# Images through DRAM written once and read several times, keys by batch, cross values behind the maxima

### Which function is being tuned?

```python
# self-attention: 16 heads of 8, relative distance clipped to +-32
Q, K, V = (x @ Wq.T), (x @ Wk.T), (x @ Wv.T)          # each (B, S, H, dk)
rel_idx = jnp.clip(pos[None, :] - pos[:, None], -MAX_REL, MAX_REL) + MAX_REL
scores = jnp.einsum('bihd,bjhd->bhij', Q, K) * inv_sqrt_dk
scores = scores + jnp.einsum('bihd,ijd->bhij', Q, rel_k_emb[rel_idx]) * inv_sqrt_dk
attn = jax.nn.softmax(scores, axis=-1)
ctx = jnp.einsum('bhij,bjhd->bihd', attn, V) + jnp.einsum('bhij,ijd->bihd', attn, rel_v_emb[rel_idx])
x = layernorm(x + (ctx.reshape(B, S, D) @ Wo.T + b_o))
# cross-attention: one head of 128, keys and values from the context, mask, softmax
x = layernorm(x + cross_attention(x, context, mask))
# network 128 -> 512 -> 512 -> 512 -> 128 with ternary weights and row scales
h = silu(tlin(x, w1)) * tlin(x, w2); h = gelu(tlin(h, h1)); h = gelu(tlin(h, h2))
x = layernorm(x + tlin(h, w3))
```

### What was edited?

The DRAM tensors hold three parts and not six slots; the reads repeat a part where two slots hold it, and the order of the parts over the slots changes with it. The keys' stack is laid out by batch: each batch is written and read by itself, batch 0 is issued by ScalarE. GpSimd fills the whole pattern under the keys. The cross values' projection moves behind the first loop into a pair of PSUM banks of the rotation, its copy and its bias with it. VectorE cuts the table before the second queries and forms the far terms before the last cut. The context stays in a buffer of its own, and the build takes a smaller scratch for dynamic transfers. Core of the diff:

```diff
-Q_PART = (0, 1, 0, 1, 0, 2)
-K_PART = (1, 1, 2, 0, 0, 0)
+Q_PART = (0, 0, 1, 1, 0, 2)
+K_PART = (1, 0, 1, 0, 2, 0)
+K_IMAGE = (2, 1, 0)
...
-PAIRS = [("rel", n) for n in range(2 * REL_GROUPS)]
+PAIRS = [("rel", n) for n in range(2 * REL_GROUPS)] + [("xv", 0)]
...
+        ctx_sb = sb("ctx_sb", [P, TOK])
...
-            k_st = sb("k_st", [P, 2, H, 2, S], BF16, stack=life)
+            k_st = sb("k_st", [P, B, H, S], BF16, stack=life)
...
-        q_way = nc.dram_tensor("q_way", [2, 2, SLOTS, D, 256], BF16, kind="Internal").ap()
-        k_way = nc.dram_tensor("k_way", [2, SLOTS, D, 512], BF16, kind="Internal").ap()
+        q_way = nc.dram_tensor("q_way", [2, 2, 3, D, 256], BF16, kind="Internal").ap()
+        k_way = nc.dram_tensor("k_way", [B, 3, D, S], BF16, kind="Internal").ap()
...
+        def stack_keys(engine, b):
+            engine.wait_ge(k_out[b], 16)
+            engine.wait_ge(pattern_set, b // 2 + 1)
+            for ip in range(2):
+                engine.dma_start(k_st[wide_rows(ip), b].rearrange("r h j -> r (h j)"),
+                                 k_way[b, 1:3].rearrange("m (d h) t -> (m d) (h t)", h=H).unsqueeze(0)
+                                 .to_broadcast([2, 2 * DK, H * S])).then_inc(k_stacked[b], 16)
+                engine.dma_start(k_st[narrow_rows(ip), b].rearrange("r h j -> r (h j)"),
+                                 k_way[b, 0:3:2].rearrange("m (d h) t -> m d (h t)", h=H)
+                                 ).then_inc(k_stacked[b], 16)
...
-            write_parts(0)
-            write_parts(1)
-            stack_parts(0)
-            stack_parts(1)
-            write_parts(2)
-            write_parts(3)
-            stack_parts(3)
-            stack_parts(2)
+            def write_queries(f):
+                sp.wait_ge(parts_done, 2 * f + 1)
                 for ip in range(2):
+                    sp.dma_start(q_way[f, ip].rearrange("m c t -> c m t"),
+                                 q_part[:, f, :, ip * 256:(ip + 1) * 256]).then_inc(q_out[f], 16)
+
+            def write_keys(half):
+                sp.wait_ge(parts_done, 2 * half + 2)
+                for e in range(2):
+                    sp.dma_start(k_way[2 * half + e].rearrange("m c t -> c m t"),
+                                 k_part[:, half, :, e * S:(e + 1) * S]).then_inc(k_out[2 * half + e], 16)
+
+            def stack_queries(f):
+                sp.wait_ge(q_out[f], 16 * 2)
+                sp.wait_ge(zeros_set, f + 1)
+                for ip in range(2):
+                    for part in range(2):
+                        rows_of = list(range(P))[wide_rows(ip)][16 * part:16 * part + 16]
+                        to = q_st[rows_of[0]:rows_of[-1] + 1:4, f, ip].rearrange("r h k b -> r (h k b)")
+                        sp.dma_start(to, q_way[f, ip, part].rearrange("(d h) t -> d (h t)", h=H).unsqueeze(0)
+                                     .to_broadcast([2, DK, H * 256])).then_inc(q_stacked[f], 16)
+                    sp.dma_start(q_st[narrow_rows(ip), f, ip].rearrange("r h k b -> r (h k b)"),
+                                 q_way[f, ip, 0:3:2].rearrange("m (d h) t -> m d (h t)", h=H)
+                                 ).then_inc(q_stacked[f], 16)
+
+            write_queries(0)
+            write_keys(0)
+            stack_queries(0)
+            stack_keys(sp, 1)
+            write_queries(1)
+            write_keys(1)
+            stack_keys(sp, 2)
+            stack_queries(1)
+            stack_keys(sp, 3)
             sp.dma_start(slide[:], relv).then_inc(ld_slide, 16)
...
-            for n in range(2):
-                pe.wait_ge(kT_copied, n + 1)
-                for e in range(4):
-                    t = 4 * n + e
-                    last = mm(ps[:, 6 + n, e * D:(e + 1) * D], ctx_sb[:, t * P:(t + 1) * P], xw_sb[:, WV, :],
-                              start=True, stop=True)
+            def cross_projection():
+                pair_free("xv", 0)
+                bank = bank_of("xv", 0)
+                for t in range(NT):
+                    last = mm(ps[:, bank + t // 4, t % 4 * D:(t % 4 + 1) * D], ctx_sb[:, t * P:(t + 1) * P],
+                              xw_sb[:, WV, :], start=True, stop=True)
                 last.then_inc(xv_ready, 1)
...
-                if f == 0 and b == 2 and g == 0:
-                    pe.wait_ge(stacked[K_CUT[1]], 16 * N_STACK)
+                if f == 0 and g == 0:
+                    pe.wait_ge(k_stacked[b], 16 * K_STACK)
...
-            pe.wait_ge(parts_done, len(CUTS))
             pe.wait_ge(table_done, 1)
-            pe.wait_ge(far_masked, 1)
-            pe.wait_ge(xv_copied, 2)
+            pe.wait_ge(kT_copied, 2)
             pe.wait_ge(v_copied, 2)
-            pe.wait_ge(stacked[Q_CUT[0]], 16 * N_STACK)
+            pe.wait_ge(q_stacked[0], 16 * Q_STACK)
             for n in range(REL_FIRST):
                 relative(n)
-            pe.wait_ge(stacked[K_CUT[0]], 16 * N_STACK)
+            pe.wait_ge(far_masked, 1)
+            pe.wait_ge(parts_done, len(CUTS))
             for u in range(AHEAD):
                 if u % G == 0 and u >= G:
                     turn_shift(u // G - 1)
                 natural(u)
                 if REL_FIRST + u < 2 * REL_GROUPS:
                     relative(REL_FIRST + u)
+            cross_projection()
...
-            act.wait_ge(ld_pattern, 16)
-            run(k_st[:, 1].rearrange("p h b j -> p (h b) j").bitcast(F32),
-                cpat[:].unsqueeze(1).to_broadcast([P, 2 * H, S // 2]), ACT.Copy).then_inc(pattern_act, 1)
+            for f in (1, 0):
+                if f == 0:
+                    act.wait_ge(parts_done, 1)
+                run(q32[:, f].rearrange("p b (e k) -> p b e k", e=2),
+                    ps[:, CUT_BANK[2 * f], :].rearrange("p (e k b) -> p b e k", e=2, b=B),
+                    ACT.Copy).then_inc(q32_copied, 1)
+            upper(3, k_part[:, 1, K_IMAGE[0], :])
...
+            stack_keys(act, 0)
...
+                if q == 13:
+                    bias_values()
...
+            cut_table()
             cut_projection(2)
-            cut_projection(3)
-            cut_table()
             dve.wait_ge(far_ready, 1)
...
+            cut_projection(3)
...
-    nc = bacc.Bacc("TRN2", target_bir_lowering=False, num_devices=1)
+    nc = bacc.Bacc("TRN2", target_bir_lowering=False, num_devices=1, dynamic_dma_scratch_size=1024)
```

More of the change, by code:

```diff
@@ L157, in build @@
             xT_sb = sb("xT_sb", [P, B, S], stack=life)
-            ctx_sb = sb("ctx_sb", [P, TOK], stack=life)
             q32 = sb("q32", [P, 2, B, P], stack=life)
@@ L209, in build @@
         q32_copied, far_ready, far_masked = sem("q32_copied"), sem("far_ready"), sem("far_masked")
-        pattern_pool, pattern_act = sem("pattern_pool"), sem("pattern_act")
+        pattern_set = sem("pattern_set")
         zeros_set = sem("zeros_set")
-        parts_out = [sem(f"parts_out{n}") for n in range(4)]
-        stacked = [sem(f"stacked{n}") for n in range(4)]
+        q_out, k_out = [sem(f"q_out{f}") for f in range(2)], [sem(f"k_out{b}") for b in range(B)]
+        q_stacked, k_stacked = [sem(f"q_stacked{f}") for f in range(2)], [sem(f"k_stacked{b}") for b in range(B)]
         far_valued, xv_biased, slide_centred = sem("far_valued"), sem("xv_biased"), sem("slide_centred")
@@ L249, in build @@
         CUTS = [("q", 0), ("k", 0), ("q", 1), ("k", 1)]
-        Q_CUT, K_CUT = (0, 2), (1, 3)
-        N_WAYS, N_STACK = 3, 4
+        CUT_BANK = (0, 1, 2, 7)
+        KT_BANK = (3, 6)
+        Q_STACK, K_STACK = 6, 4
         def unit(q):
@@ L283, in _ @@
                 sp.dma_start(dst, src).then_inc(ld_cross, 16)
[L285 to L308, removed]
-                for ip in range(2):
[L310 to L318, removed]
@@ L374, in project_keys @@
             def project_keys(half):
-                mm(ps[:, 1 + 2 * half, :], w_sb[:, WK, :], xT_sb[:, 2 * half:2 * half + 2, :],
+                mm(ps[:, CUT_BANK[1 + 2 * half], :], w_sb[:, WK, :], xT_sb[:, 2 * half:2 * half + 2, :],
                    start=True, stop=True).then_inc(proj_ready, 1)
@@ L393, in _ @@
             for n in range(2):
-                mm(ps[:, 6 + n, :], xw_sb[:, WK, :], ctx_sb[:, n * 512:(n + 1) * 512],
+                mm(ps[:, KT_BANK[n], :], xw_sb[:, WK, :], ctx_sb[:, n * 512:(n + 1) * 512],
                    start=True, stop=True).then_inc(kT_ready, 1)
@@ L398, in _ @@
             pe.wait_ge(ld_table, 16 * N_TABLE)
-            pe.wait_ge(v_copied, 1)
+            pe.wait_ge(parts_done, 2)
             for n in range(2 * B):
                 f, b = n // B, n % B
-                last = mm(ps[:, 4, n * H:(n + 1) * H], q32[:, f, b, :], blk[:, f, :], start=True, stop=True)
+                last = mm(ps[:, 1, n * H:(n + 1) * H], q32[:, f, b, :], blk[:, f, :], start=True, stop=True)
             last.then_inc(far_ready, 1)
-            for n in range(2):
-                pe.wait_ge(kT_copied, n + 1)
-                for e in range(4):
-                    t = 4 * n + e
```

(57 more changed lines are left out.)

### Where does the old version spend its time?

How to read it: one execution, slowest core, us unless ns; L and a number is a source line. 1 busy time by engine, 2 the same in 40 slices (tenths; PEclk the granted TensorE clock), 3 DMA queues, 4 the chain that set the end, 5 groups by cost and what they waited for, 6 DMA issues and landing times.

```text
span 273.0 us, 5277 instructions
## 1 busy us (share of the span) xinstructions
PE 227.8 (83%) x2170; PEld 172.5 (63%) x2170; DVE 182.6 (67%) x395; ACT 115.0 (42%) x177; POOL 60.5 (22%) x108
## 2 busy tenths in 40 slices
PE   2967898886999989898359879848689899999992
PEld 1556676664777867666347655616357788889882
DVE  6991988887999974234954715795897764735304
ACT  1573655561545455555236326202336414542220
POOL 6033022221431331001301460422510020000202
PEclk9977999997999997999859789985979999999998
DMA  5889693000000001040000065300000000000101
GB/s 159 226 269 306 213 293 131 0 17 15 2 5 2 2 7 25 2 146 10 0 2 0 2 195 191 115 0 1 2 1 0 0 0 2 0 0 2 38 0 38
DMA packets 11719, 16.54 MB, mean 61 GB/s; under 512 B 1432, under 2 KB 8856, under 8 KB 11288
## 3 DMA queue, kind: packets, MB, share of 16 engines
q1 hardware_dynamic: 11696, 16.22, 19.2%
HBM read 12.34 MB, written 3.87 MB: 59 GB/s over the span
## 4 chain that ended last, share of the span: by engine, by line
PE 47%; DVE 29%; SPq 7%; DMA 6%; issue 4%; ACT 4%; POOL 2%; POOLq 0%; DVEq 0%
PE ps L633 16%; DVE mq L1076 7%; PE ps L478 6%; PE ps L497 4%; PE ps L618 4%; PE ps L527 4%; DVE catt L1118 4%; DVE R L1099 3%; DMA q_st<-q_way 3%; SPq L294 3%; DVE q_st L1032 3%; PE ps L504 3%; PE ps L644 2%; DVE mr L1079 2%; DMA k_way<-k_part 2%
## 5 line engine op out<-in xcount | busy, mean ns | idle before, releaser
L1076 DVE TENSOR_REDUCE mq<-ps 128x2 f32<-128x512 f32 x64 | 41.0, 683 | 9.4 <-PE ps L452 9.2
L633 PE MATMUL ps<-hid,w_upper 128*128 128x512 f32 x128 | 40.0, 394 | 0.6 <-DVE w_lower L1185 0.6
L478 PE MATMUL ps<-q_st,k_st 128*128 128x128 bf16 x256 | 34.8, 293 | 2.2 <-DMA q_st<-m_way 2.2
L478 PEld LDWEIGHTS ps<-q_st,k_st 128*128 128x128 bf16 x256 | 25.8, 113 | 9.3 <-issue 5.2
L787 ACT ACTIVATE poth<-ps 128x512 f32<-128x512 f32 x32 | 19.0, 593 | 27.5 <-DVE ps L1096 27.2
L633 PEld LDWEIGHTS ps<-hid,w_upper 128*128 128x128 f32 x128 | 23.6, 188 | 5.9 <-issue 0.9
L633 PE MATMUL ps<-hid,w_lower 128*128 128x512 f32 x64 | 25.0, 390 | 0.0
L1099 DVE TENSOR_TENSOR R<-ps,R 128x512 f32<-128x512 f32 x32 | 22.1, 689 | 3.4 <-PE ps L478 3.3
L452 PE MATMUL ps<-k_st,q_st 128*64 128x256 bf16 x256 | 23.2, 297 | 1.2 <-DMA k_st<-k_way 0.8
L1096 DVE TENSOR_TENSOR ps<-ps,Rx 128x128 f32<-128x128 f32 x32 | 9.5, 296 | 21.3 <-PE ps L478 21.3
L497 PE MATMUL ps<-R,vw 128*32 128x128 f32 x256 | 15.0, 310 | 9.5 <-DVE pvs L1104 9.1
(11 more groups left out here) (135 smaller groups left out, 416.7 us busy)
## 6 DMA issues: line engine op xcount, KB each, us to landing
k_st<-k_way SPq DMA_DIRECT2D x4, 512.0 KB, 5.3
w_whole<-in_h SPq DMA_DIRECT2D x2, 1024.0 KB, 9.0
q_st<-q_way SPq DMA_DIRECT2D x4, 256.0 KB, 5.1
k_st<-k_way SPq DMA_DIRECT2D x4, 256.0 KB, 5.9
q_way<-q_part SPq DMA_DIRECT2D x4, 192.0 KB, 4.2
k_way<-k_part SPq DMA_DIRECT2D x2, 384.0 KB, 3.7
slide<-in_relv SPq DMA_DIRECT2D x1, 768.0 KB, 8.2
xT_sb<-in_xT SPq DMA_DIRECT2D x2, 256.0 KB, 3.6
```

The lines of the kernel that those rows point to most:

```text
L478: last = mm(ps[:, at, k * P:(k + 1) * P], k_st[:, b // 2, h, b % 2, jh * P:(jh + 1) * P], queries(f, b, h), start=True, stop=True)
L633: last = mm(ps[:, BANKS[f][o], :], w_part[m][:, c:c + P], hid[f][:, layer, a, k, :], start=(k == 0 and n == 0), stop=(k == NO - 1 and n == 2))
L1076: v.tensor_reduce(mq[:, at, h:h + 2], ps[:, n % 2, :].rearrange("p (h j) -> p h j", h=2), AX.X, ALU.max).then_inc(nat_read, 1)
```

### How long did it take before?

| | us |
|---|---|
| median of 3 runs (lowest to highest) | 277.21 (275.65 to 281.93) |
| the profiled execution's own time | 274.81 |
| its span in the profile | 273.0 |
| busy: PE, DVE, ACT, POOL | 227.8, 182.6, 115.0, 60.5 |
| start of the first natural matmul | 27.23 |
| start of the first matmul with the shift | 65.17 |

### Did it help?

The edit cost 23.4% of the run time.

The changed kernel takes 338.90 us (median of 4 runs, 338.39 to 341.57), the kernel before 276.43 us (4 runs). The ratio is 1.2337, 95% interval 1.2271 to 1.2402: 23% slower, where 272.8 us was forecast. Medians are over all runs, while ratios and their intervals leave out the runs more than 1.5% above the fastest of the same kernel, so a ratio can differ from the quotient of two medians.

A forecast was written before the change was run, and what follows sets the result against it. The first loop, paced by VectorE's maxima, was held to start on transfers, then on VectorE's own work. 277.2 - 4.7 (earlier start) + 0.2 (cross values) + 0.1 (second queries) = 272.8 us, range 270.3 to 276.0.

The forecast's parts named there:

- About 5 us from issue to landing: Stack reads ahead of the first loop: about 5 us each, so first queries and keys in place near 21.5 to 22.5 us.
- Halved writes and fewer issues free the way: Ahead of the first reads: bytes written to DRAM halved, write issues cut from nine to four, so the reads start earlier.
- VectorE, done with its own work at 22.2 us, as the next gate: Before the first loop: VectorE's table, cuts and far terms end at 22.2 us and then set the loop's start.
- The first natural matmul 4.7 us earlier, at 22.5 us: Start of the first loop: near 22.5 us instead of 27.23, credited with 4.7 us.
- ScalarE's queue for batch 0: Batch 0's key reads: issued from ScalarE's queue, which no longer fills a pattern (3.6 us) and should be free near 16 us.
- Cross values hidden in the wait for the shift: Behind the first loop's maxima: about 1.95 us of matmuls, nearly all hidden in TensorE's 2.22 us wait; 0.2 us charged.
- The second set of queries "just in time": In the first loop: issued some 5 us earlier, needed near 38.7 us, 0 to 2 us at risk; 0.1 us charged.
- The way to a slower kernel: Second queries still land near 43.4 us through the queue's new order, cross values unhidden: about 280 us; slower by over 2%, chance 0.05.
- Everything behind the loop moves with it: After the first loop: all later work shifts with the loop's earlier start, with no further term in the sum.

### Why was the prediction wrong?

**The main cause.** The change repeats the stored parts when it reads the images (the stacks of queries and keys) back from DRAM. These reads put an axis of 2 in front of their source: a repeat of the same rows, or two parts with a stride between them. Such transfers ran at the rate of two of the core's 16 DMA engines. In the trace the two queues together used 12.7% of 16 engines (2.03 engines) and moved 53 GB/s, where the kernel before used 94.8% and moved 274 GB/s. With only the order of the rows changed, so that 16 or 8 source rows stand in front, and everything else kept, the kernel took 277.27 us against 276.13 before (ratio 0.9988). With only such an axis of 2 put into the wide key reads of the kernel before, it took 312.18 us (one run), again at 53 GB/s. The Trainium skill, "DMA: Bandwidth & Descriptors", section "Rules for kernel authors", says this: "an outermost dim of size c < 16 — e.g. a leading zero-stride broadcast of c copies — confines the whole DMA to at most c engines". By that rule the reads get two engines, and the traces agree (12.7% and 12.5% of 16). The Trainium skill, "DMA: Bandwidth & Descriptors", section "Why a DMA increments its semaphore by 16 and not by 1", gives the rule: the number of engines is the largest up to 16 that divides the slowest axis on both sides. The destination had 32 or 16 rows in front, so by it the source decided.

**The size fits.** The stack reads are 12 of 128 KB for the queries and, for the keys, 8 of 256 KB and 8 of 128 KB: about 4.7 MB. At 53 GB/s that is 89 us (an estimate from these rows). They were issued from 13.95 us on, and the last keys in the chain of waits came at 113.42 us, 99 us later, with the writes of the second half between them.

Step by step:

- *"About 5 us from issue to landing" for the reads.* This is the step that failed: the forecast had the first queries and keys in place near 22 us, by that figure. It was the median of the old reads, whose source had 32 or 16 rows in front, taken over to reads of another shape. The first queries, issued from 13.95 us, were there at 46.1 us, and the first keys let the loop start at 50.90 us. The sum had the bytes and the number of transfers, and left out the shape of the access pattern.
- *Halved writes and fewer issues free the way.* The bytes written to DRAM fell (3.87 to 2.29 MB in all) and fewer writes were issued, as forecast. It bought nothing, because the reads, 4.7 MB and as large as before, set the end.
- *VectorE, done with its own work at 22.2 us, as the next gate.* The time was right: the last cut of the keys ended at 21.98 us (21.29 + 0.69). It was never the last gate.
- *The first natural matmul 4.7 us earlier, at 22.5 us.* Wrong even without the axis of 2 in front: with the rows reordered it started at 28.79 us, with each block sent as a transfer of its own at 27.75 us (before: 27.23). Queries of half 0 and keys of batch 0 are about 1.6 MB of reads together; with the rows reordered, between 12 and 27 us, with the next keys and the second writes among them, the DMA engines moved 213 GB/s (286 in the kernel before) and were 83% busy. Why the rate is lower there wasn't tried. With batch 0's keys back on the one queue behind the queries, the queries came 4.5 us earlier and the keys were last, at 26.2 us. With 16 source rows in front of the wide query reads, and 8 in place of 16 in front of the wide key reads, the queries came 5.6 us earlier, and the keys came at 28.4 us. I had given each transfer its own 5 us and not asked what all of them add up to.
- *ScalarE's queue for batch 0.* It was issued early, as forecast (15.2 us, with 16 forecast), but it runs on the same DMA engines. The Trainium skill, "DMA: Bandwidth & Descriptors", says so in the section "Issuing engines are not separate DMA queues"; the traces agree: in the changed kernel both queues together kept 2.03 engines busy, and with the rows reordered the queries landed at 26.99 us with batch 0 on ScalarE's queue and at 22.52 us without.
- *Cross values hidden in the wait for the shift.* Right where they went: 2.05 us of matmuls, with the scores following at once. That they left the start was taken to cost nothing, and there the traces show a price. With the rows reordered and batch 0 back on the one queue the first natural matmul started 1.03 us earlier than before, but TensorE had stood idle from about 17 to 22.5 us and ran the first units at a granted clock of 0.55, near the lower of its two levels (1.2 of 2.4 GHz), against 1.00 before. VectorE waited for it twice, and the second loop started 0.36 us later than before. That the idle time is why the clock was low is read from the traces; keeping the cross values at the start wasn't tried.
- *The second set of queries "just in time".* Wrong in the changed kernel: its writes, queued behind the slow reads, were held up at issue for 18.10 us, and TensorE waited twice for queries and four times for keys, 68.4 us in all before the second loop. The way to a slower kernel that I had named, second queries held up in the queue (280 us), did happen, but I took it to come from the order and not from the rate, which made it small. With the rows reordered TensorE did not wait for these queries, but their reads were issued at 34.02 us, 0.3 us earlier than before (34.33) and not the 5 us of the forecast. Two readings in it were off without moving the sum: 13 transfers of queries and keys, not twelve, stood ahead of the old key reads, and a set that landed 0.4 us late at 43.37 us is needed near 38.3 us after a start 4.7 us earlier, not 38.7.
- *Everything behind the loop moves with it.* Right: the second loop started 65.0 us later and the span grew by 64.5 us.

The scratch for dynamic transfers and the repeated reads of the same rows aren't causes: both are still there with the rows reordered (277.27 us) and with each block a transfer of its own (276.28 us).

### What carries over to other kernels?

Before a DMA's pattern is changed, look at the slowest axis of both sides: a repeat or a split into two parts put in front turned 16 engines into two here, while bytes and transfers look the same. Put the repeat inside, or send the blocks as transfers of their own; both gave the whole loss back here. And for a start that waits on transfers, add up the bytes of everything issued ahead of the last one needed at the rate that the trace shows, before crediting an earlier issue.

### What did the runs show of the hardware?

- Slow transfers held up the issue of those behind them. In the changed kernel the issue of one stack read took 9.02 us and of two writes 18.10 us, against mostly 0.4 to 0.7 us. In the kernel before with an unused slot put into the keys' DRAM tensor, six query writes took 20.67 us to issue. With the rows of the changed kernel reordered the longest issue of an image transfer was 3.70 us. So the two-engine reads also delayed the writes queued behind them.
- By an estimate from two engines' 53 GB/s, one DMA engine moved about 26.5 GB/s, on rows of 8 KB (the changed kernel) and of 16 KB (the kernel before with the unused slot) alike.
- The granted TensorE clock fell with the waits, and matmuls that did run were slower. The stretches of the changed kernel from 42 us to the second loop and from there to the end (length, busy time of each engine, granted clock, DMA share, GB/s):

```profile
...
42.00:130.00 88.00, 40.39 (x500) 32.05 (x500) 33.72 (x70) 21.45 (x24) 7.34 (x16) 0.68 0.16 58
130.00:230.00 100.00, 86.03 (x1156) 65.02 (x1156) 64.58 (x149) 48.20 (x84) 29.23 (x58) 0.90 0.10 30
230.00:337.00 107.00, 91.12 (x476) 70.53 (x472) 65.50 (x154) 34.85 (x58) 16.93 (x23) 0.94 0.07 23
```

0.68 of 2.4 GHz lies between the clock's two levels, 1.2 and 2.4 GHz, in a stretch in which TensorE waited for transfers again and again. The first loop of the kernel before, almost without such waits, had 1.00. The median natural matmul took 325 ns against 273. This is a small part beside the waits: TensorE's busy time grew only from 227.8 to 229.2 us.
